# A ten-pass graph network: tables loaded three groups ahead, selections cast two ahead, vectors in PSUM, shorter gather lead, work shared with ScalarE

**Profiler page.** One profiled execution on the slowest core, in us unless ns is written; L12 is line 12 of the kernel. 1 busy time (PEld: TensorE's weight loads), 2 busy tenths in 40 slices (PEclk: granted clock), 3 DMA queues, 4 the chain that ended last, 5 costly groups with the idle time before them and its releaser, 6 DMA issues.

```text
span 6518.4 us, 163150 instructions
## 1 busy us (share of the span) xinstructions
PE 5360.0 (82%) x44496; PEld 5147.3 (79%) x44497; DVE 5232.9 (80%) x8445; ACT 3933.0 (60%) x6663; POOL 4439.1 (68%) x4327
## 2 busy tenths in 40 slices
PE   5567887899998998888477777699979979996887
PEld 4456887899997997888476767699979979996887
DVE  8797887699995555999588888699968868887988
ACT  2253343699994444555244444399979979994554
POOL 2855773777756776774677777477667757766773
PEclk9799999999999999999778787799989989998999
DMA  1295554566665665887233333356545545555665
GB/s 52 82 336 181 157 160 149 159 211 214 213 199 153 177 179 170 246 247 237 77 104 103 103 103 103 100 169 177 166 141 171 168 133 168 169 158 161 198 192 168
DMA packets 653994, 1068.40 MB, mean 164 GB/s; under 512 B 135502, under 2 KB 136934, under 8 KB 653816
## 3 DMA queue, kind: packets, MB, share of 16 engines
q1 hardware_dynamic: 515832, 937.11, 43.0%
q0 software_dynamic: 137984, 129.13, 12.4%
HBM read 679.56 MB, written 386.18 MB: 163 GB/s over the span
## 4 chain that ended last, share of the span: by engine, by line
POOL 30%; PE 26%; issue 14%; DVE 13%; DMA 12%; ACT 4%; SPq 0%; DVEq 0%; POOLq 0%; ACTq 0%
PE pC L1691 17%; POOL ring L643 15%; POOL ring L654 12%; DMA ring<-table,src_row 10%; PE pB L1710 4%; POOL sorted_d L658 3%; ACT sel L771 3%; DMA sel_room<-sel_d 2%; PE pA L1700 2%; DVE sel_room L1447 2%; DVE z L1295 1%; DVE z L1299 1%; PE pB L1660 1%; ACT aT L817 1%; PE pD L1660 1%
## 5 line engine op out<-in xcount | busy, mean ns | idle before, releaser
L643 POOL DMA_INDIRECT ring<-table,src_row x3136 | 3188.7, 1017 | 1422.1 <-issue 827.5
L1691 PE MATMUL pC<-ring,sel 128*128 x25088 | 2989.2, 278 | 551.7 <-DMA ring<-table,src_row 287.9
L1691 PEld LDWEIGHTS pC<-ring,sel 128*128 128x128 f32 x25088 | 2889.1, 193 | 679.0 <-issue 662.3
L771 ACT CAST sel<-sel_room 128x2048 f32<-128x2048 uint8 x784 | 1482.8, 1891 | 741.3 <-DVE sel_room L1447 361.7
L1286 DVE TENSOR_TENSOR asum<-pC,own 128x512 f32<-128x512 f32 x784 | 535.7, 683 | 486.2 <-PE pC L1691 485.2
L1295 DVE TENSOR_TENSOR z<-pB,dinv 128x512 f32<-128x512 f32 x784 | 539.8, 689 | 231.7 <-PE pB L1710 220.1
L658 POOL DMA_INDIRECT sorted_d<-kept x392 | 484.0, 1235 | 235.1 <-issue 123.8
L793 ACT COPY aT<-pA 128x512 f32<-128x512 f32 x784 | 445.4, 568 | 321.0 <-PE pA L1700 320.9
L787 ACT ACTIVATE tnew<-xc,dinv 128x64 f32<-128x64 f32 x2352 | 592.1, 334 | 1.8 <-DVE xc L1351 1.6
L654 POOL DMA_INDIRECT ring<-table,src_key x392 | 383.5, 978 | 210.0 <-issue 119.2
L809 ACT ACTIVATE sq<-xc 128x512 f32<-128x512 f32 x294 | 185.4, 631 | 515.6 <-DVE xc L1333 515.5
(11 more groups left out here) (259 smaller groups left out, 7257.9 us busy)
## 6 DMA issues: line engine op xcount, KB each, us to landing
table<-tnew SPq DMA_DIRECT2D x882, 256.0 KB
own<-table SPq DMA_DIRECT2D x784, 256.0 KB
sel_room<-sel_d SPq DMA_DIRECT2D x686, 256.0 KB
xres<-xnew SPq DMA_DIRECT2D x294, 256.0 KB
xt<-xres SPq DMA_DIRECT2D x294, 256.0 KB
xt<-in_x SPq DMA_DIRECT2D x196, 256.0 KB
ring<-table,src_row POOLq DMA_INDIRECT x3136
plain<-hh SPq DMA_DIRECT2D x98, 256.0 KB, 3.7
```

The lines of the kernel that those rows point to most:

```text
L643: pool.indirect_dma_start(ring[:, (b % RB) * U + j, :], None, table[k - 1], bass.IndirectOffsetOnAxis(ap=row["src"][:, b * U + j:b * U + j ...
L771: nc.scalar.copy(sel32[:, q % 2].rearrange("p k n -> p (k n)"), sel[:, q].rearrange("p k n -> p (k n)")).then_inc(s["f_sel"], 1)
L1691: ins = nc.tensor.matmul(pC[q % 2][:, j * D:j * D + width], sel32[:, q % 2, 2 * j + e, :], columns[:, bass.ds(spot[2 * j + e], width)], st ...
```

**Old kernel.**

- median of three runs (lowest, highest): 6498.98 us (6487.65, 6515.61)
- the profiled execution: own time, span: 6520.12 us, 6518.4 us
- TensorE, busy share of the span: 82%
- VectorE: 80%
- GpSimd: 68%
- ScalarE: 60%
- gather (L643), mean of 3,136: 1.017 us
- the 32 products of a group's sum (L1691), in the chain: 3.78 us
- cast of a selection table (L771), mean of 784: 1.891 us
- VectorE on 128x512 (L1295, L1299, L1351), mean of one: 0.69 us; 98 of L1351: 67.8 us
- ScalarE on 128x64 (L787), mean of 2,352: 0.334 us

**Task.**

```python
edge_index = stack([src, dst]); relu_ln = lambda x: maximum(layernorm(x), 0)
x = x + gated(relu_ln(x))      # two graph convolutions, then h * sigmoid([h, x] @ Wg.T + bg)
x = x + two_convs(relu_ln(x))  # relu(conv(relu(conv(h))))
x = x + attention(relu_ln(x))  # softmax over each node's edges, 4 heads
x = x + rounds(relu_ln(x))     # 4 times: x = layernorm(agg(x @ W) + b) * gamma + beta
# conv(h): dinv * (sum over the edges into a node, and the node itself, of (dinv * h)[src]) @ W + b
```

**Patch.** Own rows and selection tables are loaded three groups ahead (the bytes also built three ahead in CONV_A), and the cast is done two ahead, at another place in ScalarE's order. Where an operation of VectorE would read two SBUF operands, the vector that is spread over the group (degree factor, bias, centred bias, 1/std, gamma, beta) is read from a PSUM copy, except in CONV_GATE. Attention stores x + beta for LAST, which drops its own addition of beta. In CONV_RES ScalarE writes half of each group's normed rows. The sum of group m waits for batch m+1 and one gather (`lead_in`) of batch m+2, and AHEAD falls from 2 to 1, which also moves attention's sums one step earlier.

```diff
-AHEAD = 2
+AHEAD = 1
+        held = two_banks[3]
+        dinv_ps, iota_made, bias_ps = held[:, 0:NBLK], held[:, NBLK:NBLK + P], held[:, NBLK + P:NBLK + P + D]
+        round_ps = held[:, 512:512 + 3 * D].rearrange("p (k d) -> p k d", k=3)
+        rstd_ps = held[:, 512 + 3 * D:512 + 3 * D + S4 * GB].rearrange("p (a s) -> p a s", a=S4)
...
             def fast_loads(k, n, u, it):
-                    live, m, q, turn = at(n, u, it, -2)
+                    live, m, q, turn = at(n, u, it, -3)
...
                     if k in WRITES_X:
-                        sp.dma_start(grp(xres[WRITES_X.index(k)], m), xnew[:, q, :]).then_inc(st_x[q], 16)
-                    after(sp, "f_out", k, m)
+                        sp.dma_start(grp(xres[WRITES_X.index(k)], m), (own if k == ATT_RES else xnew)[:, q, :]).then_inc(st_x[q], 16)
+                    after(sp, "f_half" if k == CONV_RES else "f_out", k, m)
...
             def fast_gather(k, b):
                 for j in range(U):
                     pool.indirect_dma_start(ring[:, (b % RB) * U + j, :], None, table[k - 1],
-                                            bass.IndirectOffsetOnAxis(ap=row["src"][:, b * U + j:b * U + j + 1], axis=0)).then_inc(raw_in[q], 16)
+                                            bass.IndirectOffsetOnAxis(ap=row["src"][:, b * U + j:b * U + j + 1], axis=0)).then_inc(raw_in[q] if j else lead_in[q], 16)
...
             def fast_select(k, n, u, it):
-                live, m, q, turn = at(n, u, it, -1)
+                live, m, q, turn = at(n, u, it, -2)
...
             def fast(k, n, u, it):   # ScalarE
-                fast_select(k, n, u, it)
...
+                if live and k == CONV_RES:
+                    after(act, "f_out", k, m)
+                    for j in range(HB, GB):
+                        ins = nc.scalar.activation(tnew[:, q, j * D:(j + 1) * D], xc[:, q, j * D:(j + 1) * D], ACT.Relu, scale=rstd[:, q, j:j + 1])
+                    ins.then_inc(s["f_half"], 1)
...
+                fast_select(k, n, u, it)
                 live, m, q, turn = at(n, u, it, x_part(k))
                 if live and k in LN_RELU + ROUNDS:
...
             def fast(k, n, u, it):   # VectorE
-                        nc.vector.tensor_tensor(zt, zt, bcent[:].unsqueeze(1).to_broadcast([P, GB, D]), ALU.add).then_inc(s["f_z"], 1)
+                        nc.vector.tensor_tensor(zt, zt, rvec(0), ALU.add).then_inc(s["f_z"], 1)
-                        link(nc.vector.tensor_tensor(zt, zt, vec(BIAS[k]), ALU.add))
+                        b = vec(BIAS[k]) if k == CONV_GATE else bias_ps.unsqueeze(1).to_broadcast([P, GB, D])
+                        link(nc.vector.tensor_tensor(zt, zt, b, ALU.add))
-                        nc.vector.scalar_tensor_tensor(b3(tnew[:, q, :]), zt, 0.0, col(dinv, m), ALU.max, ALU.mult).then_inc(s["f_out"], 1)
+                        nc.vector.scalar_tensor_tensor(b3(tnew[:, q, :]), zt, 0.0, col(dinv_ps, m), ALU.max, ALU.mult).then_inc(s["f_out"], 1)
...
+                    if k == ATT_RES:
+                        nc.vector.tensor_tensor(b3(own[:, q, :]), xn, vec(B_BETA), ALU.add).then_inc(s["f_x"], 1)
...
-                    r = rstd[:, q, :]
+                    r = rstd_ps[:, q, :] if k in ROUNDS else rstd[:, q, :]
-                        nc.vector.scalar_tensor_tensor(b3(tnew[:, q, :]), b3(xc[:, q, :]), 0.0, spread(r), ALU.max, ALU.mult).then_inc(s["f_out"], 1)
+                        w = HB if k == CONV_RES else GB
+                        nc.vector.scalar_tensor_tensor(b3(tnew[:, q, :])[:, 0:w, :], b3(xc[:, q, :])[:, 0:w, :], 0.0,
+                                                       spread(r)[:, 0:w, :], ALU.max, ALU.mult).then_inc(s["f_out"], 1)
-                        link(nc.vector.tensor_tensor(b3(xc[:, q, :]), b3(xc[:, q, :]), vec(B_GAMMA), ALU.mult))
-                        ins = nc.vector.tensor_tensor(b3(xc[:, q, :]), b3(xc[:, q, :]), vec(B_BETA), ALU.add)
+                        link(nc.vector.tensor_tensor(b3(xc[:, q, :]), b3(xc[:, q, :]), rvec(1), ALU.mult))
...
             def select(n, u, it):
-                live, m, q, turn = at(n, u, it, -2)
+                live, m, q, turn = at(n, u, it, -3)
...
             def fast(k, n, u, it):   # TensorE
-                        pe.wait_ge(raw_in[(u + AHEAD) % S4], 16 * U * (it + (u + AHEAD) // S4 + 1 + raw_before(k, (u + AHEAD) % S4)))
+                        for sems, off, each in ((raw_in, AHEAD, U - 1), (lead_in, AHEAD + 1, 1)):
+                            pe.wait_ge(sems[(u + off) % S4], 16 * each * (it + (u + off) // S4 + 1 + raw_before(k, (u + off) % S4)))
```

More of the change, by code:

```diff
@@ L45 @@
 EARLY = NT - 2 * NIT
-NEAR = (BACK + AHEAD) * GB
+NEAR = (BACK + AHEAD + 1) * GB
 S4 = 4
-FULL = (NIT - AHEAD) // S4
+FULL = (NIT - 3) // S4
 (FIRST, CONV_A, CONV_GATE, CONV_B, CONV_RES, ATT_RES, ROUND_A, ROUND_B, ROUND_C, LAST) = range(10)
@@ L225, in gnn_kernel @@
         iota_ps = pA[1][:, 0:P]
-        iota_made = pD[0][:, 0:P]
+        held = two_banks[3]
+        dinv_ps, iota_made, bias_ps = held[:, 0:NBLK], held[:, NBLK:NBLK + P], held[:, NBLK + P:NBLK + P + D]
+        round_ps = held[:, 512:512 + 3 * D].rearrange("p (k d) -> p k d", k=3)
+        rstd_ps = held[:, 512 + 3 * D:512 + 3 * D + S4 * GB].rearrange("p (a s) -> p a s", a=S4)
         apart = [pB[0], pB[1], pD[0], pD[1]]
@@ L233, in gnn_kernel @@
                  "row_in c1 c2 oht_ready oht_used flag_ready fast_wt "
-                 "f_sel f_agg f_add f_trans f_evac f_mm f_z f_sqin f_sq f_var f_std f_pre f_x f_out "
+                 "f_half held_in f_sel f_agg f_add f_trans f_evac f_mm f_z f_sqin f_sq f_var f_std f_pre f_x f_out "
                  "f_cat f_gtr f_gev f_gmm f_gin f_gate chz chx chn sel_made dst_done late_done go const_in iota mask oh_ready oh_used deg_done root_done norm_done zero_ready zero_out zero_pay  "
@@ L251, in gnn_kernel @@
         raw_in = [sem(f"raw_in{u}") for u in range(S4)]
+        lead_in = [sem(f"lead_in{u}") for u in range(S4)]
         st_t = [sem(f"st_t{u}") for u in range(S4)]
@@ L298, in gnn_kernel @@
         KINDS["f_z"] = ROUNDS
+        KINDS["f_half"] = (CONV_RES,)
         KINDS |= {ev: (FIRST,) + CONVS for ev in "f_trans f_evac f_mm".split()}
@@ L533, in _ @@
                 for k in range(10):
-                    for n in (-2, -1):
+                    for n in (-3, -2, -1):
                         fast_loads(k, n, n, 0)
@@ L613, in _ @@
             nc.gpsimd.iota(tiles_p[:], [[TP, 4]], base=0, channel_multiplier=1, allow_small_or_imprecise_dtypes=True).then_inc(s["iota"], 1)
-            nc.gpsimd.iota(near_base, [[GB, NIT], [0, U]], base=-(AHEAD - 1) * GB, channel_multiplier=0, allow_small_or_imprecise_dtypes=True).then_inc(s["iota"], 1)
+            nc.gpsimd.iota(near_base, [[GB, NIT], [0, U]], base=-AHEAD * GB, channel_multiplier=0, allow_small_or_imprecise_dtypes=True).then_inc(s["iota"], 1)
             nc.gpsimd.iota(tile0[:], [[U, NG], [0, GB]], base=0, channel_multiplier=0, allow_small_or_imprecise_dtypes=True).then_inc(s["iota"], 1)
@@ L639, in fast_gather @@
                 if b >= S4:
-                    pool.wait_ge(raw_in[q], 16 * U * (b // S4 + raw_before(k, q)))
+                    pool.wait_ge(raw_in[q], 16 * (U - 1) * (b // S4 + raw_before(k, q)))
+                    pool.wait_ge(lead_in[q], 16 * (b // S4 + raw_before(k, q)))
                 pool.sem_inc(s["go"], 1)
@@ L852, in _ @@
                     if k in CONVS:
-                        fast_select(k, -1, -1, 0)
+                        for n in (-2, -1):
+                            fast_select(k, n, n, 0)
                     if k == ATT_RES:
@@ L1047, in drift @@
                 link(nc.vector.tensor_tensor(size, first_tile, tile0[:], ALU.subtract))
-                link(nc.vector.tensor_scalar(hits2[:, 0:NBLK], size, float(U * (AHEAD - 1) + U - 2), None, ALU.is_gt))
+                link(nc.vector.tensor_scalar(hits2[:, 0:NBLK], size, float(U * AHEAD + U - 2), None, ALU.is_gt))
                 link(nc.vector.tensor_scalar(hits2[:, NBLK:2 * NBLK], size, float(-U * BACK), None, ALU.is_lt))
@@ L1266, in _ @@
             Z_LINKS = {CONV_A: 2, CONV_B: 2, CONV_GATE: 2, CONV_RES: 2, ATT_RES: 2, ROUND_A: 1, ROUND_B: 1, ROUND_C: 1, LAST: 1}
-            X_LINKS = {k: 2 if k == CONV_GATE else 1 for k in LN_RELU[1:]}
-            N_LINKS = {k: 2 for k in LN_RELU} | {CONV_RES: 1} | {k: 3 for k in ROUNDS} | {LAST: 4}
+            X_LINKS = {k: 1 if k == CONV_RES else 2 for k in LN_RELU[1:]}
+            N_LINKS = {k: 2 for k in LN_RELU} | {CONV_RES: 1} | {k: 3 for k in ROUNDS} | {LAST: 3}
             CHAINS = {"chz": lambda k: NG * sum(Z_LINKS.get(j, 0) for j in range(k)),
@@ L1271, in _, with rvec, hold @@
                       "chn": lambda k: NG * sum(N_LINKS.get(j, 0) for j in range(k))}
+            def rvec(j):
+                return round_ps[:, j, :].unsqueeze(1).to_broadcast([P, GB, D])
+            def hold(k):
```

(37 more changed lines are left out.)

**Effect.** The edit hardly moved the run time (-0.49%).

The kernel after takes 6472.86 us (median of 14 runs, 6460.25 to 6492.02), the kernel before, in the same series, 6509.18 us. The ratio is 0.9951, 95% interval 0.9937 to 0.9964: faster by half a per cent, where 184 us (2.8%) were forecast.

The account below looks back on a forecast made before the run. GpSimd's gathers, about 5.3 us a group, were taken to bound gather passes, TensorE nearly as much; three passes ran slower. 65 + 55 + 30 + 45 + 5 + 32 - 25 = 207 us, taken as 185: 6,315 us, range 6,230 to 6,410.

Parts of the forecast that it names:

- the term of the rounds: In ROUND_A, ROUND_B and ROUND_C, vectors in PSUM speed gathers until TensorE limits: about 15 us each, 45 us.
- a way to end slower: TensorE caps every pass, the cast's new place delays squares, attention's addition slows its gathers: 6,550 us; slower 0.03.
- CONV_A: In this pass, selection three ahead stretches the 11.87 us loop over three groups, to about 5.25 us a group: 65 us.
- LAST: In the last pass, an earlier selection load and one VectorE addition less (67.8 us) give about 55 us.
- CONV_RES: In this pass, bound by VectorE's eight operations of 0.69 us, half a store product goes to ScalarE: 30 us.
- Gathers free of meetings: In the rounds, gathers take 1.33 us beside two-SBUF-operand VectorE operations, 0.94 us beside PSUM reads; PSUM vectors remove such meetings.
- The lead: At each pass's edge, three gathers less to wait for, about 4 us, give 8 x 4 = 32 us.
- CONV_GATE: This pass was forecast to hardly change.
- Attention: Attention, bound by eight gathers a group, gains an addition with two SBUF operands: 98 x 0.25 = 25 us lost.
- CONV_B: In this pass, vectors in PSUM free gathers of meetings, with TensorE the next limit: 5 us gained.

Follow-up runs that it names:

- the four experiments: Kernel after with cast behind square (6334.16 us), that with SBUF vectors (6377.87 us), or whole batches awaited (6498.85 us); kernel before with only loads, selection, cast moved (6518.77 us).

**Why the prediction was wrong.**

The forecast was 6,315 us, 184 us less than before; the change brought half a per cent. The main cause is ScalarE's order of work in ROUND_A, ROUND_B and ROUND_C. The change put the cast of the selection table ahead of the square instead of behind it. Before, the cast (1.9 us) covered most of the time in which VectorE comes to sum the squares (0.69 us) that ScalarE's next work, the root, waits for; the root still waited 0.33 us a group in ROUND_B, at a pace that GpSimd set. After, nothing covers it, and ScalarE, which has 5.0 us of work a group (442.84 us for 1,056 operations, twelve a group, in ROUND_A of before), stands idle for 0.75 us besides. A group went from 5.2 to 5.4 us, GpSimd's pace, to 5.85 us, ScalarE's. The rounds went from 553, 569 and 570 us to about 601 us each: 114 us lost. With that one call moved back behind the square, and all else of the change kept, they took 551, 549 and 549 us and the kernel 6334.16 us, 0.975 of before, which the range of 6,230 to 6,410 us would have held. With the loads ahead and the moved cast alone, and none of the rest, they took 604 us.

**The step that failed** is the term of the rounds: "TensorE is the next limit: about 15 us in each of three rounds", with the cast's new place in ScalarE's order put at nothing. Beside GpSimd two engines were near full, not one: from 4240 to 4700 us of before, in ROUND_A, TensorE was busy for 445.83 of 460 us and ScalarE for 442.84. ScalarE had 0.2 us a group to spare, and the new order asked for 0.75 us. In ROUND_B of the kernel after, TensorE is busy for only 419.68 of 480 us, while ScalarE's 416.20 us of work and 63.6 us of the root's wait fill the stretch. The size of the term was not far off: with the cast put back behind the square the rounds came out 42 us below before, where 45 us, and some 12 us of the shorter lead, were forecast. The forecast did name the cast's new place as a way to end slower, but as a delay of the squares and only along with two other losses, and gave ending slower 3 chances in 100. It was worth walking through ScalarE's step once: square last, root first, and the sum between them on another engine.

**CONV_A**, whose loop of sum, selection, cast and sum was to stretch from two groups to three: right, and in size. 65 us were forecast, as 98 x 0.7, which is 69; it fell from 603.6 to 539.2 us, and with the loads, the selection and the cast moved alone to 538.1 us.

**LAST**, forecast 55 us less by the earlier loads and one addition fewer: 83 us less. The loads and the cast alone gave 32. The other 51 came with the addition of beta moved to attention, the short lead (5 us) and PSUM (5 us); the addition alone, which leaves about 41, was not run by itself.

**CONV_RES**, forecast 30 us less since VectorE bounds it and half of a store product goes from VectorE to ScalarE: 22 us less, but for another reason. VectorE was not full before (busy for 477.56 of 520 us from 2560 us on). With the loads and cast moved alone and the product whole on VectorE it took 574.1 us from the first gather to the last product of sums; with the product halved, the same whole batches awaited and the bias read from PSUM, 573.7 us. So no gain of the half is to be seen. The rows suggest why: behind that product VectorE waits for the square of the values that it has just centred. In the timeline of the kernel after:

```profile
2703.78 0.63 ACT L820 ACTIVATE sq<-xc 128x512 f32<-128x512 f32 x1 [0.88 <-DVE xc L1362]
2703.90 0.43 DVE L1375 SCALAR_TENSOR_TENSOR tnew<-xc,rstd 128x256 f32<-128x256 f32 x1
2704.54 0.69 DVE L1305 TENSOR_REDUCE var<-sq 128x8 f32<-128x512 f32 x1 [0.21 <-ACT sq L820]
```

The product shrank from 0.69 to 0.43 us and uncovered 0.21 us of waiting: it had been filling the time of the square. What CONV_RES did win came from the cast ahead of the square: the square there waits for VectorE, and a cast behind it waits too (TensorE waited 62.2 us for casts from 2560 to 3080 us of before). With the cast put back behind the square and all else kept, it took 595.4 us instead of 570.4.

**Gathers free of meetings** with VectorE operations that have two SBUF operands, by vectors read from PSUM: right as a mechanism. The mean gather of the rounds fell from 1.00 to 1.05 us to 0.944 us. But the kernel after spent it at the end of the pass: GpSimd waited 92.8 us for the last store where it had waited 39.9 us. With the cast behind the square, reading from SBUF again cost 18 us in the three rounds.

**The lead** (a group's sum waits for one gather of the batch two ahead instead of four), forecast at 32 us: 26 by the times and 39 by the spans in one run that awaited whole batches again. **CONV_GATE**, forecast to stay, became 11 us shorter, and that run took 10.5 us of it back.

**Attention**, forecast 25 us slower for its new addition: attention, from the last product of sums in CONV_RES to the first gather of ROUND_A, took 1,087 us before and 1,095 after, and 1,089 to 1,102 in the four experiments, with and without the addition, so it is not to be seen.

**CONV_B** became 7 us longer, where 5 less were forecast. Its sums now wait on two semaphores a group; with one wait it took 535.3 us, and 543.5 to 545.5 us in every run with two. Every one of these also copies vectors to PSUM at the start of the pass; that the second wait is the cost was not tested by itself.

**What to carry to other kernels.**

When work is moved ahead to take it off a loop, read what it covered where it stood: in these traces ScalarE works in the order of its program, and a long independent operation between two steps that depend on each other through a second engine hides that round trip. Take the next limits of a stage from the busy time of all engines in that stage's window, not from the share of the whole span, and walk through the order of each one that is near full: here TensorE and ScalarE were both at 96 to 97%, and a wait of 0.75 us a group was more than ScalarE had room for. And where one body serves stages with different dependences, an order is to be chosen for each: the cast ahead of the square saved 25 us in CONV_RES and cost 156 us in the rounds.

**What the runs showed of the hardware.**

A gather that GpSimd issues takes 0.94 to 0.95 us beside VectorE operations with at most one SBUF operand, and longer beside one that has two. In ROUND_C of the kernel before (without the first and last 30 gathers, worked out from the starts and ends in the trace) the 95 gathers that overlap no such operation take 0.944 us on average, the 237 that overlap one 1.10 us. The number of these operations is not all: with the loads and the cast moved alone there are as many in a longer group, 174 gathers overlap one, and they take 1.32 us. The means of a window of ROUND_C were 1.057 us before, 1.144 us with the loads and cast alone, and 0.944 us with the vectors in PSUM. The Trainium skill, page "SBUF — State Buffer", section "Who interferes with whom", says that a VectorE instruction with two SBUF inputs contends with a GpSimd instruction that reads SBUF; the trace agrees by these times, and adds that an indirect gather by GpSimd counts as one.

Reading the vector that is spread over the group from PSUM cost VectorE nothing. The lines of VectorE by form, first before (operation, shapes xcount, busy us, mean ns, idle before):

```profile
L1297 DVE TENSOR_TENSOR z<-z,bcent 128x512 f32<-128x512 f32 x392 | 271.5, 693 | 13.4
L1350 DVE TENSOR_TENSOR xc<-xc,bsb 128x512 f32<-128x512 f32 x392 | 271.2, 692 | 13.4
```

then after:

```profile
L1381 DVE TENSOR_TENSOR xc<-xc,pD 128x512 f32<-128x512 f32 x392 | 269.1, 687 | 13.5
L1323 DVE TENSOR_TENSOR z<-z,pD 128x512 f32<-128x512 f32 x392 | 269.1, 686 | 13.5
```

The Trainium skill, page "Perfetto Trace Analysis", section "Optimizing Scalar/DVE Operations", gives VectorE a longer access time on PSUM (about 125 ns) than on SBUF (about 60 ns). Here, with one operand of two in PSUM, the operation is 5 to 7 ns shorter, so the measurement goes against that figure for this form; why it is shorter is not shown.
